# Output projection of a linear-attention layer: tiles in pairs from seven products instead of eight

**Profile.** The page is one execution under the profiler, slowest core; times in us unless marked ns, Lnnn a source line. Parts: engine busy times, 40 slices in busy tenths (PEclk is TensorE's granted clock), DMA queues, the critical chain, the costliest instruction groups (busy, mean ns, idle before and its releaser), DMA issues.

```text
span 2738.5 us, 41280 instructions; the slowest of 8 cores (2725.5 to 2738.5 us)
## 1 busy us (share of the span) xinstructions
PE 2659.3 (97%) x14092; PEld 1267.2 (46%) x14092; DVE 1505.0 (55%) x2588; ACT 884.4 (32%) x1191; POOL 332.3 (12%) x398
## 2 busy tenths in 40 slices
PE   5999999999999999999999999998999999999997
PEld 2555555555554444444444444443444444444443
DVE  3767776666665000556555565544665555565554
ACT  3444443333333212222222233332322222233332
POOL 1222223333222000000000000000000000000000
PEclk9999999999999999999999999999999999999999
DMA  9535657756312543455555536777544445435764
GB/s 192 115 65 90 117 100 128 118 79 134 80 61 46 134 114 114 81 88 84 91 88 105 91 79 154 184 200 178 104 82 92 89 82 113 89 80 142 185 187 129
DMA packets 75386, 306.89 MB, mean 112 GB/s; under 512 B 8880, under 2 KB 17200, under 8 KB 55216
## 3 DMA queue, kind: packets, MB, share of 16 engines
q0 software_dynamic: 29072, 195.11, 38.9%
q1 hardware_dynamic: 46112, 109.13, 14.5%
HBM read 409.14 MB, written 67.11 MB: 174 GB/s over the span
## 4 chain that ended last, share of the span: by engine, by line
PE 88%; DMA 4%; DVE 4%; issue 2%; ACT 2%; SPq 0%; DVEq 0%; POOL 0%; ACTq 0%; POOLq 0%
PE pb L740 38%; PE pb L566 19%; PE pb L825 18%; PE pb L687 8%; DMA wsl<-wv 2%; DMA ein_l<-xT 1%; DVE bnst L928 1%; PE pb L629 1%; PE pb L600 1%; PE pb L577 1%; PE pb L609 0%; DVE kb L983 0%; PE pb L619 0%; ACT qkT L1363 0%; PE pb L656 0%
## 5 line engine op out<-in xcount | busy, mean ns | idle before, releaser
L566 PE MATMUL pb<-wsl,xnT 128*128 128x512 bf16 x3072 | 699.8, 381 | 12.8 <-DMA wsl<-wq 5.2
L566 PEld LDWEIGHTS pb<-wsl,xnT 128*128 128x128 f16 x3072 | 292.0, 98 | 336.3 <-issue 20.7
L740 PE MATMUL pb<-xt,raw 128*128 128x512 f16 x1408 | 333.3, 380 | 1.7 <-ACT gset L1446 1.7
L1140 DVE TENSOR_TENSOR glow<-pb,glow 128x512 f32<-128x512 f32 x88 | 60.9, 692 | 369.7 <-PE pb L740 369.7
L1140 DVE TENSOR_TENSOR gset<-pb,gset 128x512 f32<-128x512 f32 x176 | 121.4, 690 | 206.5 <-PE pb L740 148.7
L740 PEld LDWEIGHTS pb<-xt,raw 128*128 128x128 f16 x1408 | 137.6, 98 | 169.6 <-issue 4.6
L825 PE MATMUL pb<-gu,wdr 128*128 128x512 bf16 x968 | 213.2, 379 | 0.0
L740 PE MATMUL pb<-xr,raw 128*128 128x512 f16 x704 | 170.9, 387 | 10.1 <-DVE raw L1101 7.2
L1468 ACT ACTIVATE wdr<-wdr,nzero 128x2816 f16<-128x2816 f16 x64 | 166.2, 2632 | 43.1 <-DMA wdr<-wdc 43.1
L687 PE MATMUL pb<-yto,wob 128*128 128x512 bf16 x768 | 177.5, 381 | 0.0
L426 POOL DMA_DIRECT2D raw<-wgu x86 | 46.3, 538 | 1060.4 <-DVE wsum L1134 518.0
(11 more groups left out here) (138 smaller groups left out, 3422.6 us busy)
## 6 DMA issues: line engine op xcount, KB each, us to landing
raw<-wgu POOLq DMA_DIRECT2D x88, 1024.0 KB, 9.8
wdr<-wdc POOLq DMA_DIRECT2D x64, 704.0 KB, 6.7
wdc<-wd POOLq DMA_DIRECT2D x16, 1408.0 KB, 15.9
xb<-x SPq DMA_DIRECT2D x16, 1024.0 KB, 6.1
s_sp<-sst SPq DMA_DIRECT2D x16, 1024.0 KB, 8.3
yT<-eg SPq DMA_DIRECT2D x64, 256.0 KB, 4.3
ein_s<-s_sp SPq DMA_DIRECT2D x62, 256.0 KB, 6.8
ein_x<-xT SPq DMA_DIRECT2D x62, 256.0 KB, 8.2
```

The costliest lines, as they stand in the source:

```text
L566: mm = e.matmul(pb[i][:], xcols(k, c), wsl[slot][:, k * 512:(k + 1) * 512], start=(k == 0), stop=(k == KT - 1))
L740: mm = e.matmul(bank[:], wt[:, a + k * 128:a + (k + 1) * 128], x[:, b + k * step:b + k * step + 512], start=(first and k == 0), stop=(k == ...
L1140: e.tensor_tensor(etiles(m)[t][:], bank[:], etiles(m)[t][:], ALU.add).then_inc(signal, 1)
```

**Timings so far.**

- time, median of 3 runs: 2741.73 us
- profiled execution, its time: 2740.35 us
- profiled execution, span of the slowest core: 2738.5 us
- spans of the eight cores: 2725.5 to 2738.5 us
- granted TensorE clock, all cores: 0.992 to 0.995
- TensorE busy: 2659.3 us (97%)
- VectorE busy: 1505.0 us (55%)
- ScalarE busy: 884.4 us (32%)
- 867 to 1092 us (output projection): TensorE, VectorE, ScalarE busy: 224.12, 16.22, 45.91 us of 225.00

**Computes.**

```python
xn = _layernorm(x)                                  # x: (8, 2048, 2048), one entry on each core
# s = recurrent attention of xn, 16 heads of 128:
q, k, v = split(xn @ Wq), split(xn @ Wk), split(xn @ Wv)
beta = clip(sigmoid(xn @ Wg + bg))
def step(carry, inp):                               # scan over the 2048 positions
    S = S * b_t + pk_t * v_t;  z = z * b_t + pk_t
    return (S, z), (pq_t @ S) / (sum(pq_t * z) + EPS)
s = y @ Wo + bo                                     # y: (2048, 2048), Wo: (2048, 2048)
# feed-forward with int32 weights of 8-bit range, zero point 128, hidden size 5632:
gate, up = silu(_qlinear(xn, wq_gate, s_gate)), _qlinear(xn, wq_up, s_up)
g = silu(_qlinear(gate * up, wq_down, s_down))
return x + s * g
```

**Patch.** Tile 0 and tile 1 of the output projection stay plain. The other 14 tiles are taken as seven pairs, each in two units of 1024 positions. Such a unit is a product of a 2x2 block of weights and a 2x2 block of y; it was eight products of eight matmuls and is now seven, of weights or sums of them (`osum`, and the sum kept in place in `wop`) and of quarters of y or differences of them (`ydiff`). VectorE makes the sums and the differences, in bf16. One PSUM bank takes products 1, 6, 7 and 4 in turn, and ScalarE copies it out after each of them (`out_keep`); VectorE adds the banks of products 2, 5 and 3 to those copies (`out_result`). The results are stored as 256 KB tiles `ot`, eight in rotation. Weights of a pair come in one load. The sums of x for gate and the first gate tile's preparation move from the start of the stage to its last two units. The first three gate weight tiles are cast to f16 in DRAM (`wguc`) in steps 37, 39 and 41 of the recurrence, and loaded from there in both halves.

```diff
...
-    wo_h = ext("wo", [DT, 128, KT * 128], F32)
+    wo_h = ext("wo", [NP, 128, 2 * KT * 128], F32)
...
     wdc = ext("wdc", [NP, 2, 128, 4 * KQ * 128], F16, "Internal")
 
...
-    wob = [at(f"wob{i}", 128, KT * 128, BF16, o) for i, o in
-           enumerate([BASE + 90112] + [W_SLOT[3] + i * 4096 for i in range(3)])]
-    sst = [at(f"sst{i}", 128, L, F32, W_SLOT[4] + i * 8192) for i in range(2)]
+    wob = [at("wob0", 128, KT * 128, BF16, BASE + 90112), at("wob1", 128, KT * 128, BF16, BASE + 86016)]
+    wop = [at(f"wop{i}", 128, 4096, BF16, BASE + 73728 + i * 8192) for i in range(2)]
+    osum = [at(f"osum{i}", 128, 3072, BF16, WB + i * 6144) for i in range(2)]
+    ydiff = [[at(f"ydiff{t}{i}", 128, 4096, BF16, BASE + (126976, 49152)[t] + i * 8192) for i in range(3)]
+             for t in range(2)]
+    ot = [at(f"ot{i}", 128, 512, F32, BASE + o) for i, o in
+          enumerate([167936 + i * 2048 for i in range(4)] + [92160, 204800, 206848, 208896])]
     xr = [xnT[:, 0:KT * LH], at("xr1", 128, KT * LH, F16, BASE + 90112)[:]]
...
-        WO_LAST = [WO_BANK.index(b) for b in range(8)]
+        NUO = 2 * (NP - 1)
+
+        def out_a(u):
+
+            return (u + 1) % 3
+
+        def out_pair(u):
+
+            return 1 + u // 2
+
+        def copied(u, what):
+
+            if what == "e1":
+                return out_act, 4 * u if u else 1
+            return out_act, 4 * u + (2, 3, 4 + (u < NUO - 1))[("u2", "u3", "c21").index(what)]
+
+        def combined(u, what):
+
+            return out_sum_ve, 3 * u + 1 + ("c11", "c22", "c12").index(what)
+
+        def out_tile(u, role):
+
+            return 4 * (u % 2) + role
 
...
                     if w in CAST:
                         i = CAST.index(w)
                         e.dma_start(wdc[i // 2, i % 2, :, :], wd_h[i // 2, i % 2, :, :]).then_inc(wdc_out, 16)
+                    if w in (37, 39, 41):
+                        i = (w - 37) // 2
...
-                        e.dma_start(wob[0][:], wo_h[0, :, :]).then_inc(wo_in[0], 16)
+                        e.dma_start(wob[0][:], wo_h[0, :, 0:KT * 128]).then_inc(wo_in[0], 16)
                     if w == NU:
                         e.wait_ge(k_mm, NU)
-                        for dt in range(1, 4):
-                            e.dma_start(wob[dt][:], wo_h[dt, :, :]).then_inc(wo_in[dt], 16)
+                        e.wait_ge(q_fin, NU)
+                        e.dma_start(wob[1][:], wo_h[0, :, KT * 128:]).then_inc(wo_in[1], 16)
+                        e.wait_ge(q_mm, NU)
+                        e.dma_start(wop[0][:], wo_h[1, :, :]).then_inc(wop_in[0], 16)
                         e.wait_ge(v_mm, NU)
                         e.wait_ge(xn_out, 16)
+                        e.wait_ge(wguc_out, 16 * 3)
                         for m in range(2):
-                            e.dma_start(raw(m)[:], wgu_h[m, :, :]).then_inc(raw_in[m], 16)
-                for dt in range(4, DT):
-                    e.wait_ge(wo_mm, 4 * (dt - 3))
-                    e.dma_start(wob[dt % 4][:], wo_h[dt, :, :]).then_inc(wo_in[dt % 4], 16)
+                            e.dma_start(raw(m)[:], wguc[m, :, :]).then_inc(raw_in[m], 16)
+                for d in range(2, NP):
+                    if d == 2:
+                        e.wait_ge(wo_mm, 8)
+                    else:
+                        e.wait_ge(o_mm[4], 2 * (d - 2))
+                        e.wait_ge(osum_ve, 4 * (d - 2))
+                    e.dma_start(wop[(d - 1) % 2][:], wo_h[d, :, :]).then_inc(wop_in[(d - 1) % 2], 16)
...
                 def down_weights(tp, s):
                     if tp == 0 and s == 0:
                         e.wait_ge(wdc_out, 16 * 2 * NP)
+                        for i in range(4, 8):
+                            e.wait_ge(s_out[i], 16 * 8)
                     for a in range(2):
                         if s in (2, 3):
                             e.wait_ge(plain_mm, tp * 8 + 4 * (s - 2) + 2 * a + 2)
@@ -440,6 +483,8 @@
 
                 for tp in range(2):
                     if tp == 0:
+                        for i in range(4):
+                            e.wait_ge(s_out[i], 16 * 8)
                         ffn_weights(2)
                     else:
                         e.wait_ge(d_mm[6], 14)
...
-                    e.wait_ge(wo_act, 4 * (dt + 1))
-                    e.dma_start(s_sp[dt, :, :], sst[dt % 2][:]).then_inc(s_out[dt % 2], 16)
-                for i in range(2):
-                    e.wait_ge(s_out[i], 16 * DT // 2)
+                for i in range(8):
+                    e.wait_ge(wo_act, i + 1)
+                    e.dma_start(s_sp[i // 4, :, i % 4 * 512:(i % 4 + 1) * 512], ot[i][:]).then_inc(s_out[i], 16)
+                for u in range(NUO):
+                    dt, c0 = 2 * out_pair(u), u % 2 * 1024
+                    for done, role, a, j in ((combined(u, "c11"), 0, 0, 0), (combined(u, "c22"), 2, 1, 1),
+                                             (copied(u, "c21"), 3, 1, 0), (combined(u, "c12"), 1, 0, 1)):
+                        e.wait_ge(*done)
+                        o = out_tile(u, role)
+                        e.dma_start(s_sp[dt + a, :, c0 + j * 512:c0 + j * 512 + 512], ot[o][:]
+                                    ).then_inc(s_out[o], 16)
+                for i in range(8):
...
+                        mm = e.matmul(pb[WO_BANK[dt * 4 + tb]][:], wob[dt][:, k * 128:(k + 1) * 128], yT_cols(k, tb),
                                       start=(k == 0), stop=(k == KT - 1))
                     if k1 == KT:
                         mm.then_inc(wo_mm, 1)
...
                     out_proj(0, tb, 12, KT)
-                for dt in range(1, DT):
-                    for tb in range(4):
-                        out_proj(dt, tb, 0, KT)
+                for tb in range(4):
+                    out_proj(1, tb, 0, KT)
+
+                def out_product(bank, wt, a, cols, first=True):
+                    for k in range(8):
+                        mm = e.matmul(pb[bank][:], wt[:, a + k * 128:a + (k + 1) * 128], cols(k),
+                                      start=(first and k == 0), stop=(k == 7), skip_group_check=not first)
+                    return mm
+
+                def y_quarter(b, tb):
+
+                    return lambda k: yT_cols(8 * b + k, tb)
+
+                def y_diff(t, i):
+
+                    return lambda k: ydiff[t][i][:, k * 512:(k + 1) * 512]
+
+                def o1(u):
+                    d, t = out_pair(u), u % 2
+                    if t == 0:
+                        e.wait_ge(wop_in[(d - 1) % 2], 16 * ((d - 1) // 2 + 1))
+                    if u < 3:
+                        e.wait_ge(wo_act, (1, 3, 0)[u] + 1)
+                    else:
+                        e.wait_ge(*copied(u - 3, "c21"))
+                    out_product(BANKS_A[0][out_a(u)], wop[(d - 1) % 2], 0, y_quarter(0, 2 * t)).then_inc(o_mm[1], 1)
+
+                def o2(u):
+                    d, t = out_pair(u), u % 2
+                    if u < 2:
+                        e.wait_ge(wo_act, (2, 7)[u] + 1)
+                    else:
+                        e.wait_ge(*combined(u - 2, "c11"))
+                    out_product(BANKS_B[0][u % 2], wop[(d - 1) % 2], 1024, y_quarter(1, 2 * t)).then_inc(o_mm[2], 1)
+
+                def o5(u):
+                    d, t = out_pair(u), u % 2
+                    e.wait_ge(osum_ve, 4 * d - 3)
+                    if u < 3:
+                        e.wait_ge(wo_act, (5, 6, 4)[u] + 1)
+                    else:
+                        e.wait_ge(*combined(u - 3, "c12"))
+                    if u < 2:
+                        e.wait_ge(ydiff_ve, 8 * t + 2)
+                    out_product(BANKS_C[0][out_a(u)], wop[(d - 1) % 2], 2048, y_diff(t, 0)).then_inc(o_mm[5], 1)
+
+                def o6(u):
+                    d, t = out_pair(u), u % 2
+                    e.wait_ge(*copied(u, "e1"))
+                    e.wait_ge(osum_ve, 4 * d - 2)
+                    if u < 2:
+                        e.wait_ge(ydiff_ve, 8 * t + 4)
+                    out_product(BANKS_A[0][out_a(u)], osum[d % 2], 0, y_diff(t, 1), False).then_inc(o_mm[6], 1)
+
+                def o7(u):
+                    d, t = out_pair(u), u % 2
+                    e.wait_ge(*copied(u, "u2"))
+                    e.wait_ge(osum_ve, 4 * d - 1)
+                    if u < 2:
+                        e.wait_ge(ydiff_ve, 8 * t + 6)
+                    out_product(BANKS_A[0][out_a(u)], osum[d % 2], 1024, y_quarter(0, 2 * t + 1), False
+                                ).then_inc(o_mm[7], 1)
+
+                def o4(u):
+                    d, t = out_pair(u), u % 2
+                    e.wait_ge(*copied(u, "u3"))
+                    if u < 2:
+                        e.wait_ge(ydiff_ve, 8 * t + 8)
+                    out_product(BANKS_A[0][out_a(u)], wop[(d - 1) % 2], 3072, y_diff(t, 2), False
+                                ).then_inc(o_mm[4], 1)
+
+                def o3(u):
```

(198 more changed lines are left out.)

**Estimate beforehand.** TensorE was taken to bound the kernel where the change acts, in an unbroken run of projection matmuls. The sum was 2741.7 - 24.2 (matmuls removed) + 2 (allowances) = 2719.5 us, range 2714 to 2731 us.

**After the run.** Change in run time: -1.2%.

| | before | after |
|---|---|---|
| time, median | 2741.15 us | 2708.32 us |
| profiled execution, its time | 2740.35 us | 2707.63 us |
| span of the slowest core | 2738.5 us (core 6) | 2706.1 us (core 4) |
| TensorE matmul records | 14092 | 13980 |

The ratio is 0.988, 95% interval 0.9867 to 0.9894: faster by 32.8 us. The medians count every run; the ratios leave out those in which one die ran at a lower granted clock (here one of each kernel, 3087.99 and 3105.71 us).

A forecast was written before the change was run, and what follows sets the result against it.

The forecast's parts named there:

- 112 matmuls fewer, all on the path: Output projection: seven pairs of tiles go from 128 to 112 matmuls each, at 0.216 us a matmul, saving 24.2 us.
- VectorE and ScalarE keep up: Projection: about 19 us of differences plus sums fit VectorE's idle time; each ScalarE copy hides behind a 1.7 us product.
- the strongest way to end slower: Projection: unhidden copies, three 0.6 us waits in 14 units, give back 25 us; late first weights add 8: about 2750 us.
- the plain blocks: Start of the projection: eight plain blocks keep TensorE until about 896 us; the first sum is wanted about 3 us later.
- the allowance of 2 us: 1 us for queue load from casts in steps 37 to 41, another 1 us for first pair and hand-over to gate.
- the casts ahead: Recurrence, steps 37 to 41: casting three gate tiles ahead loads the queue, allowed 1 us.

**Why the gain was right for the projection and too small in all.**

The main cause of the result is the projection: with the seven products alone, and no cast copy, the kernel took 2714.24 us against 2740.21 us before on the same chip, ratio 0.9911 (0.9895 to 0.9928), or 24.4 us (19.7 to 28.8) by the ratio and 26.0 us by the medians. The second cause is that the second half's first gate tiles come from a copy in f16: with that alone the kernel took 2733.25 us, ratio 0.9968 (0.9947 to 0.9989). The two ratios multiply to 0.988, the ratio of the whole change; as each is known to 0.002 only, they could have missed it by more.

**Right: 112 matmuls fewer, all on the path.** The prediction took one product in eight off 14 tiles, each matmul at its price in the chain of waits, 24.2 us in all. Projection and first gate stage became 24.0 us shorter on the slowest core. The Trainium skill, "TensorE: Matmul & The Clock Gate", section "Wait — 56ns, not 53.3ns?", gives 215.7 ns from start to start of matmuls of 512 columns at 2.4 GHz; by this the trace agrees, with 165.76 us / 768 = 215.8 ns.

**Right: VectorE and ScalarE keep up.** The prediction held that the added sums fit in VectorE's idle time and that each copy out of the accumulating PSUM bank hides behind a product. The differences of y cost 1.2 us each, the sums 0.69 us, and between two results VectorE still idled 6.06 us. The seven products of all 14 units stand in the chain of waits as one piece of 768 matmuls with no wait in it, broken only by gate's first product. So the strongest way to end slower, 0.6 us of bare copy three times in each unit (25 us), did not occur at all. One detail was off without effect: the plain blocks kept TensorE until 900.8 us and not 896 us, which gave VectorE more time for the first sums.

**Wrong: the allowance of 2 us.** The prediction kept one microsecond for the casts in the recurrence and one for the first pair and the hand-over to gate. With the casts the recurrence lasted 845.2 us and without them 845.3 us, and TensorE's chain shows no wait before the first product or at the hand-over. Without this term the sum would have been 2717.5 us, still 9 us above the time.

**Wrong: the second half was left out of the sum.** This is the step that failed. The prediction priced the casts ahead as a load on the queue only, and never asked who reads the copy. The diff has both halves read it, and the second reads it where DMA sets the pace: in some 35 us SyncE's queue must bring back x while GpSimd's queue brings gate's first tiles. A tile from int32 took 5.6 us of all 16 engines for each MB landed, from f16 2.8 us. Before, VectorE sat idle for 12.06 us until a piece of x landed, 2.5 us after gate's first tile, and TensorE waited behind it. With the cheaper loads the last piece of x landed 23.9 us after its issue instead of 29.0 us, TensorE lost the wait of 2.99 us for it, its first wait shrank from 7.15 to 5.52 us, and the stretch from the first half's last down matmul to the second half's first went from 552.8 to 544.6 us by the median of the cores.

Two runs show that this is the cause and not a by-product of the projection. With only the second half put back to int32 and everything else as changed, the last piece of x landed after 27.9 to 29.7 us again, the stretch was 549.3 us and the time 2713.66 us. With f16 tiles and two needless copies of 1 MB behind them, it landed after 34.0 to 37.5 us, the stretch was 559.0 us and the time 2724.09 us, though on the slowest core the first gate tile came 6.7 us sooner after its issue than in the changed kernel. What the int32 loads cost is the time of the DMA engines in that burst (in the kernel before they were 98 to 100% busy over 20 us of it), and x pays it. Whether the engines themselves or the memory behind them set that pace was not separated. The Trainium skill, "DMA: Bandwidth & Descriptors", section "Rules for kernel authors", says that DMAs issued from different engines all run on the same 16 DMA engines and interleave. The trace agrees: a transfer on GpSimd's queue made those on SyncE's queue land about 12 us later (22.2 to 23.9 us became 34.0 to 37.5 us).

**How much of it, and what stays open.** By the median of the cores, projection and first gate stage became 24.1 us shorter and the stretch from down to down, named above, 8.2 us, together 32.3 of the 32.8 us. Of the 8.2 us the cast copy explains about 6: putting the second half back to int32 cost 5.3 us, leaving the copy out altogether cost 5.9 us, and adding it to the kernel before gained 7 us. The other 2 us stay open. With the seven products and no copy at all the stretch was 550.8 us, 2.0 us below that of the kernel before, whose loads are the same. Fewer matmuls ran at half the clock there (a median of 14.5 per core against 23, worth 1.8 us), but why is not shown, and in a single profile the stretch varies between 541.1 and 547.3 us among the cores of the changed kernel. The forecast was 11.2 us too long: about 6 us of that is the copy in the second half, 2 us the allowance, 2 us this open part, and 0.6 us the median of the kernel before, which was 2741.73 us when the forecast was made and is 2741.15 us over all its runs.

**What to carry to other kernels.**

When a change moves data into another form or place, list every reader of it in the diff, also those in later stages, and price each where it reads. At a hand-over where operands are reloaded, add up the time of all DMA engines over all queues; a transfer that nobody waits for delays the one that everybody waits for (two needless copies of 1 MB cost 16 us here). Seven products instead of eight were worth their full matmul count here, in an order of products that gives each copy out of the accumulating bank a whole other product to hide behind; what another order costs was not run.

**What the hardware showed that was not expected.**

A wait of TensorE at this hand-over costs more than its length, since the granted clock falls behind it. The windows of the kernel before across the hand-over (window: us, busy TensorE, its loads, VectorE, ScalarE, GpSimd, then the granted clock, DMA share, GB/s):

```profile
1887.00:1897.00 10.00, 8.89 (x42) 3.81 (x39) 0.19 (x1) 0.60 (x1) 0.47 (x1) 1.00 1.00 231
1897.00:1907.00 10.00, 3.57 (x8) 1.02 (x8) 7.21 (x8) 1.95 (x3) 0.00 (x0) 0.71 0.98 263
1907.00:1917.00 10.00, 6.21 (x16) 2.14 (x16) 4.96 (x6) 0.00 (x0) 0.53 (x1) 0.61 0.88 131
```

After, the two windows around the first gate matmuls:

```profile
1874.70:1884.70 10.00, 5.24 (x14) 1.88 (x15) 8.83 (x9) 1.95 (x3) 0.00 (x0) 0.66 0.93 280
1884.70:1894.70 10.00, 6.30 (x23) 2.20 (x22) 9.30 (x13) 5.33 (x4) 0.53 (x1) 0.83 0.73 246
```

The clock has two levels, 1.2 and 2.4 GHz, so 0.61 means mostly the lower one: behind the wait of 7.15 us eight matmuls took 3.57 us, where eight in the steady stage take 1.89 us. Counting matmul records longer than 0.55 us in the first 60 us of the second gate stage gives a median of 23 per core before and 13.5 after; at 0.216 us extra for each that is 5.0 and 2.9 us. So about 2 us of the gain at the hand-over is clock that did not fall. It does not come with the cast copy, though: with the second half put back to int32 the count stayed at 13.5, with no copy at all it was 14.5.

How far x is delayed goes with the time that the other queue takes of the DMA engines. Two copies of 1 MB from DRAM to DRAM moved the last piece of x from 23.9 to 37.3 us on the slowest cores, two loads from int32 in place of f16 only to 29.0 us. But the copies come on top of the f16 loads, while the int32 loads replace them. By estimate, two f16 loads take 2.10 x 2.8 = 5.9 us of all engines; the copies then added 18.4 - 5.9 = 12.5 us, and x came 13.4 us later; int32 added 11.8 - 5.9 = 5.9 us, and x came 5.1 us later. For each MB landed a copy took 6.0 us by this estimate, about as much as a load from int32 (5.6 us).
